# Transformer layer on 8 cores: the residual loaded by ScalarE's queue and partly added in PSUM, norms split by halves, first feed-forward links on half the columns

## The edit

The residual rows are loaded by ScalarE's DMA queue in groups 2 and 3, instead of SyncE's after the last rotation. For tile 0's first half and tile 1's second half TensorE adds them to the projection's bank, as a product with 65536 times the identity; the norm takes these halves from PSUM, with its epsilon scaled alike. Tile 0's second half is added by VectorE, tile 1's first half by ScalarE and GpSimd. Tile 0 is normalised by ScalarE and tile 1 by VectorE, in halves, here and at the end of the kernel. The sums of the last group's probabilities are made before its values, in another bank; VectorE instead of GpSimd makes the low half of the last attention output; the last passes of the projection are reordered; fewer idle matmuls are issued. First links wait for the first half of the columns, and the scheduler places the group sums later.

```diff
@@ -134,10 +134,12 @@
-IDLE_FIRST, IDLE_ROWS, IDLE_BIAS, IDLE_TURN, IDLE_GROUP = 10, {5: 5, 6: 11}, 12, (16, 5), 9
+IDLE_FIRST, IDLE_ROWS, IDLE_BIAS, IDLE_TURN, IDLE_GROUP = 10, {5: 5, 6: 11}, 12, (11, 4), 4
 WO_FROM = 4
...
 OUT_TILES = {5: (0, 1), 6: (2, 3, 4), 7: (5,)}
+RESID_FROM = 2
+RESID_BY_PE = (0, 3)
@@ -175,6 +177,7 @@
...
 SILU_TAKES, HIDDEN_TAKES, HALVES_TAKE, SUMS_TAKE = 3.5, 3.85, 10.5, {"act": 6.9, "dve": 3.85}
+SECOND_HALF = 14.0
 LEAST_RATIO, LEAST_SCALE = 2.0 ** -40, 1e-30
@@ -242,7 +245,7 @@
...
         if not grouped:
-            found.append((0, 1, 2.5, ("group_sums", 0, 0)))
+            found.append((SECOND_HALF, 1, 2.5, ("group_sums", 0, 0)))
         for i in range(IT):
@@ -340,6 +343,9 @@
...
         power = sb("power", [P, 1], F32)
+        wide = sb("wide", [P, 1], F32)
+        centre = sb("centre", [P, 2], F32)
+        ident_wide = sb("ident_wide", [P, P], F32)
         v = sb("v", [P, BLOCKS, KV], F32)
@@ -382,8 +388,8 @@
...
         silu, hidden = ([view(k_stack, (2 * a + n) * 2 * T, T, F32) for n in range(2)] for a in range(2))
-        resid_part = [view(k_stack, (4 + 2 * n) * 2 * T, 2 * T, F32) for n in range(2)]
-        final_part = resid_part
+        final_part = [view(k_stack, (4 + 2 * n) * 2 * T, 2 * T, F32) for n in range(2)]
+        resid_part = final_part[0]
         scale_size, scale_max = view(rope_stage, 0, SCALES, F32), view(rope_stage, 2 * SCALES, 2 * IT + NT, F32)
@@ -391,6 +397,7 @@
...
         bias_t = bank[7][:, :].bitcast(F16)
+        last_sums = bank[7][:, 0:T]
@@ -584,14 +592,14 @@
...
             for t in range(TILES):
-                sp.dma_start(y[:, t, :], d["x_own"][t * P:(t + 1) * P, :]).then_inc(resid_in, 16)
                 for kt in range(2):
                     load_wo(WO_RING + 2 * t + kt)
-            for t in range(TILES):
-                for h in range(2):
-                    sp.wait_ge(normed, TILES + t + 1)
-                    half = slice(512 * h, 512 * (h + 1))
-                    sp.dma_start(d["out"][t * P:(t + 1) * P, half], y[:, t, half]).then_inc(stored, 16)
+            for h in range(2):
+                half = slice(512 * h, 512 * (h + 1))
+                sp.wait_ge(normed_act, 2 + h + 1)
+                sp.dma_start(d["out"][0:P, half], y[:, 0, half]).then_inc(stored, 16)
+            sp.wait_ge(normed_dve, 4)
+            sp.dma_start(d["out"][P:2 * P, 512:HID], y[:, 1, 512:HID]).then_inc(stored, 16)
             sp.wait_ge(stored, 16 * 2 * TILES)
@@ -644,6 +652,7 @@
...
             nc.gpsimd.memset(power[:, :], -0.5).then_inc(pool_set, 1)
+            nc.gpsimd.memset(wide[:, :], W_SCALE * W_SCALE).then_inc(pool_set, 1)
             nc.gpsimd.memset(ones[:, :], 1.0).then_inc(pool_set, 1)
@@ -662,6 +671,10 @@
...
                     edges(g + 1)
+                if g == RESID_FROM + TILES + 1:
+                    pool.wait_ge(resid_in, 16 * TILES)
+                    part = y[:, TILES - 1, 0:512]
+                    nc.gpsimd.tensor_tensor(part, part, wide.broadcast_to([P, 512]), ALU.mult).then_inc(resid_scaled, 1)
                 if g == KV_HEADS - 2:
@@ -670,23 +683,15 @@
...
                         load_weights(k)
-            low_o(KV_HEADS - 1)
-
             def norm_power(n):
...
-            def add_residual(h):
-
-                part = y[:, TILES - 1, 512 * h:512 * (h + 1)]
-                pool.wait_ge(resid_in, 16 * TILES)
-                pool.wait_ge(resid_out, h + 1)
-                nc.gpsimd.tensor_tensor(part, part, resid_part[h], ALU.add).then_inc(resid_pool, 1)
-
-            add_residual(0)
-            norm_power(0)
-            add_residual(1)
-            norm_power(1)
+            pool.wait_ge(resid_out, 1)
+            part = y[:, TILES - 1, 0:512]
+            nc.gpsimd.tensor_tensor(part, part, resid_part, ALU.add).then_inc(resid_pool, 1)
+            for t in range(TILES):
+                norm_power(t)
             for k in range(FIRST_PAIRS, PAIRS):
@@ -806,19 +811,28 @@
...
                         cast_z()
+                    if u == 4 and RESID_FROM <= g < RESID_FROM + TILES:
+                        t = g - RESID_FROM
+                        act.dma_start(y[:, t, :], d["x_own"][t * P:(t + 1) * P, :]).then_inc(resid_in, 16)
+                    if u == 4 and g == RESID_FROM + TILES:
+                        copy(ident_wide[:, :], ident32[:, :], scale=W_SCALE * W_SCALE).then_inc(ident_set, 1)
                     if u == 3 and g == 2:
...
                     high_wo(2 * (g + 1 - WO_FROM))
+            act.wait_ge(pool_set, 4)
+            nc.scalar.activation(silu[0][:, 0:1], nothing[:, 0:1], ACT.Silu)
             high_o(KV_HEADS - 1)
-            for h in range(2):
-                n = 2 * (TILES - 1) + h
-                act.wait_ge(out_proj, n + 1)
-                copy(resid_part[h], bank[O_BANKS[n]][:, :], scale=1.0 / (W_SCALE * W_SCALE)).then_inc(resid_out, 1)
-            act.wait_ge(pool_set, 3)
-            nc.scalar.activation(silu[0][:, 0:1], nothing[:, 0:1], ACT.Silu)
-
+            def norm_first(n, halves_):
+                act.wait_ge(centre_set, n // TILES + 1)
+                for h in range(2):
+                    nc.scalar.activation(y[:, 0, 512 * h:512 * (h + 1)], halves_[h], ACT.Identity, bias=centre[:, n // TILES:n // TILES + 1],
+                                         scale=rstd[:, n:n + 1]).then_inc(normed_act, 1)
+
+            act.wait_ge(out_proj, 3)
+            copy(resid_part, bank[O_BANKS[2]][:, :]).then_inc(resid_out, 1)
+            norm_first(0, (bank[O_BANKS[0]][:, :], y[:, 0, 512:HID]))
             for t in range(TILES):
@@ -868,15 +882,19 @@
...
                 copy(final_part[h], final_bank(h, TILES - 1)[:, :], scale=1.0 / S_SCALE).then_inc(final_out, 1)
+            norm_first(TILES, (y[:, 0, 0:512], y[:, 0, 512:HID]))
+            act.wait_ge(normed_dve, 3)
+            act.dma_start(d["out"][P:2 * P, 0:512], y[:, 1, 0:512]).then_inc(stored, 16)
...
         def _(pe):
-            def product(out, lhs, rhs, tiles=range(KT)):
+            def product(out, lhs, rhs, tiles=range(KT), begins=True):
...
                     a, c = PARTS[n]
-                    return nc.tensor.matmul(out, lhs(a, kt), rhs(c, kt), start=(kt == 0 and n == 0), stop=(kt == KT - 1 and n == len(PARTS) - 1))
+                    return nc.tensor.matmul(out, lhs(a, kt), rhs(c, kt), start=(begins and kt == 0 and n == 0),
+                                            stop=(kt == KT - 1 and n == len(PARTS) - 1), skip_group_check=not begins)
                 return [lambda kt=kt, n=n: one(kt, n) for kt in tiles for n in range(len(PARTS))]
@@ -975,19 +993,34 @@
...
                 if g == 0:
-                    pe.wait_ge(pool_set, 3)
+                    pe.wait_ge(pool_set, 4)
                     pe.wait_ge(rope_read, ROPE_AT["q", AHEAD] + 1)
-                for to, lhs in ((o_psum, lambda b: v[:, b, HD * g:HD * (g + 1)]), (sum_psum, lambda b: ones[:, :])):
+                def over_keys(to, lhs):
                     for b in range(BLOCKS):
...
                                                     start=(b == 0), stop=True, skip_group_check=True)
-                last.then_inc(pv_done, 1)
+                    return last
+
+                if g == KV_HEADS - 1:
+                    pe.wait_ge(bias_in, 2 * KV_HEADS)
+                    over_keys(last_sums, lambda b: ones[:, :]).then_inc(sums_ready, 1)
+                    over_keys(o_psum, lambda b: v[:, b, HD * g:HD * (g + 1)]).then_inc(pv_done, 1)
+                else:
+                    over_keys(o_psum, lambda b: v[:, b, HD * g:HD * (g + 1)])
+                    over_keys(sum_psum, lambda b: ones[:, :]).then_inc(pv_done, 1)
...
                 return product(bank[O_BANKS[n]][:, :], lambda a, kt: ot[a][:, kt, t * P:(t + 1) * P],
-                               lambda a, kt: wo[a][:, kt, h * 512:(h + 1) * 512], tiles)
+                               lambda a, kt: wo[a][:, kt, h * 512:(h + 1) * 512], tiles, begins=n not in RESID_BY_PE)
+
+            def residual(n):
+
+                t, h = divmod(n, 2)
+                for part in (0, T):
+                    nc.tensor.matmul(bank[O_BANKS[n]][:, part:part + T], ident_wide[:, :], y[:, t, 512 * h + part:512 * h + part + T],
+                                     start=(part == 0), stop=False, skip_group_check=True)
@@ -1025,11 +1058,17 @@
...
                     pe.wait_ge(rope_read, len(ROPES))
+                    if g == OUT_FROM:
+                        pe.wait_ge(resid_in, 16 * TILES)
+                        pe.wait_ge(ident_set, 1)
+                        residual(2 * TILES - 1)
                     beside += output(2 * TILES - 1, OUT_TILES[g])
...
                         pe.wait_ge(s_read, UNITS * KV_HEADS)
-                        for n in range(2 * TILES - 1):
+                        residual(0)
+                        for n in range(1, 2 * TILES - 1):
                             beside += output(n, range(KT - 2))
```

(125 more changed lines are left out.)

## The program it belongs to

```python
x = hidden_states                                  # (4, 512, 1024) f32
x = layernorm(x + attention(x, wq, wk, wv, wo))    # 32 heads, 8 kv heads, rope, head dim 32
x = layernorm(x + ffn(x))                          # inner size 3584
# attention: causal; a key is allowed in the first 128, the last 128, or in the 8 chunks of 16 with the largest maxima
# layernorm(x) = (x - mean) / sqrt(var + 1e-5)
# ffn: int32 weights, (w - zero) * scale in groups of 128 rows;  down(silu(x @ gate) * (x @ up))
```

## Baseline

| Of the profile of before | |
|---|---|
| Spans of the 8 cores | 331.2 to 340.5 us |
| Busy share of the span: TensorE, VectorE, ScalarE, GpSimd | 91%, 76%, 65%, 28% |
| Chain that ended last, by engine | PE 63%, DMA 17%, DVE 7%, POOL 3%, ACT 1% |
| `row_inv` and `inv_turned`: transpose, reciprocal, transpose (DVE, L1263 to L1265) | 0.45, 0.20, 0.45 us |
| low half of the last attention output (POOL, L633) | 0.66 us |
| statistics of one half (DVE, L1355) | 0.68 us |
| norm of a whole tile (DVE, L1364) | 0.81 and 1.66 us |
| copy of a projection bank (ACT, L717) | 0.6 us |
| high half of one bank (ACT, L717), low half (DVE, L1383) | 0.55, 0.65 us |
| transposes of one bank (PE, L1069) | 0.55 us |
| transposes of tile 1 start, end | 163.33, 164.42 us |
| idle matmuls after them (PE, L895) | 9, 0.23 us each |

### One profiled run, no edit

The page is one execution under the profiler, slowest core; times in us unless marked ns, Lnnn a source line. Parts: engine busy times, 40 slices in busy tenths (PEclk is TensorE's granted clock), DMA queues, the critical chain, the costliest instruction groups (busy, mean ns, idle before and its releaser), DMA issues.

```text
span 340.5 us, 7214 instructions; the slowest of 8 cores (331.2 to 340.5 us)
## 1 busy us (share of the span) xinstructions
PE 308.5 (91%) x2824; PEld 235.9 (69%) x2824; DVE 260.4 (76%) x551; ACT 221.7 (65%) x511; POOL 97.0 (28%) x135
## 2 busy tenths in 40 slices
PE   7978896698998878999999999999999999999990
PEld 2534774476775545454788888888888888888880
DVE  2779377467999957967688787888888888888765
ACT  4764332144568767213399998898888888888850
POOL 4004810156346414404303022121223131212313
PEclk9999999799999989999999999999999999999997
DMA  7989653303556481999799957378667854000003
GB/s 185 291 257 281 158 159 105 101 16 64 195 167 93 116 312 26 182 163 182 123 163 175 167 123 146 65 165 162 117 115 164 174 101 100 2 1 2 2 0 123
DMA packets 17839, 44.64 MB, mean 131 GB/s; under 512 B 2306, under 2 KB 10242, under 8 KB 15958
## 3 DMA queue, kind: packets, MB, share of 16 engines
q0 software_dynamic: 2016, 22.02, 35.4%
q1 hardware_dynamic: 15790, 22.16, 23.3%
HBM read 63.23 MB, written 2.97 MB: 194 GB/s over the span
## 4 chain that ended last, share of the span: by engine, by line
PE 63%; DMA 17%; DVE 7%; SPq 5%; POOL 3%; issue 2%; ACT 1%; POOLq 0%; ACTq 0%
PE bank L1106 29%; PE bank L1119 14%; PE bank L879 7%; DMA q_turned<-rope_stage 5%; DMA k_turned<-rope_stage 3%; PE bank L983 3%; SPq L521 2%; DMA w_in<-w_second 2%; DMA q_stack<-q_turned 2%; DMA w_in<-w_first 2%; PE bank L1127 2%; PE bank L1089 2%; DMA edge_diag<-edge 1%; PE bank L938 1%; PE bank L964 1%
## 5 line engine op out<-in xcount | busy, mean ns | idle before, releaser
L1404 DVE TENSOR_TENSOR bank<-bank,scales_in_sbuf 128x512 f32<-128x512 f32 x174 | 120.8, 698 | 28.6 <-PE bank L1106 16.9
L841 ACT ACTIVATE bank<-bank,scales_in_sbuf 128x256 f32<-128x256 f32 x316 | 128.3, 444 | 21.9 <-PE bank L1106 13.5
L1106 PE MATMUL bank<-q_stack,x_space 128*128 128x256 f16 x384 | 52.5, 273 | 0.1
L697 POOL CAST rope_stage<-k_stack 128x256 f16<-128x256 f32 x28 | 11.0, 394 | 120.6 <-PE bank L1119 101.8
L800 ACT ACTIVATE x_space<-bank 128x512 f32<-128x512 f32 (+2 forms) x48 | 24.4, 525 | 26.4 <-PE bank L967 16.8
L1106 PEld LDWEIGHTS bank<-q_stack,x_space 128*128 128x128 f16 x384 | 36.2, 98 | 6.2 <-DVE bank L1404 0.4
L1106 PE MATMUL bank<-q_stack,wq_space 128*128 128x256 f16 x256 | 36.0, 272 | 0.0
L879 PE MATMUL bank<-x_space,wq_space 128*128 128x256 f16 x192 | 28.5, 281 | 2.0 <-DVE wq_space L1187 1.9
L1229 DVE TENSOR_REDUCE chunk_max<-bank 128x32 f32<-128x512 f32 x32 | 21.3, 684 | 9.7 <-PE bank L940 9.6
L1106 PEld LDWEIGHTS bank<-q_stack,wq_space 128*128 128x128 f16 x256 | 24.2, 98 | 3.7
L1119 PE MATMUL bank<-rope_stage,x_space 128*128 128x256 f16 x192 | 25.9, 273 | 0.0
(11 more groups left out here) (128 smaller groups left out, 547.6 us busy)
## 6 DMA issues: line engine op xcount, KB each, us to landing
x_space<-w POOLq DMA_DIRECT2D x6, 1536.0 KB, 16.5
wq_space<-w POOLq DMA_DIRECT2D x4, 1536.0 KB, 12.4
w_in<-woT SPq DMA_DIRECT2D x8, 512.0 KB, 6.5
slot_space<-w POOLq DMA_DIRECT2D x2, 1536.0 KB, 11.8
kv_space<-w POOLq DMA_DIRECT2D x2, 1536.0 KB, 13.0
w_in<-w_late SPq DMA_DIRECT2D x8, 320.0 KB, 5.6
x_space<-xT SPq DMA_DIRECT2D x8, 256.0 KB, 5.5
w_in<-w_second SPq DMA_DIRECT2D x8, 256.0 KB, 6.6
```

Of the source, the lines that this page charges most:

```text
L697: nc.gpsimd.tensor_copy(hs[0][i % HALVES], hidden[i % 2]).then_inc(h_hi, 1)
L841: last = nc.scalar.activation(part, part, ACT.Copy, scale=by[:, half:half + 1])
L1106: last = nc.tensor.matmul(halves[chain(i)][:, half, :], weights(i)[:, half * HID + g * P:half * HID + (g + 1) * P], x1s[a][:, g, :], start ...
L1404: nc.vector.tensor_tensor(halves[b], halves[b], over_tokens(by), ALU.mult).then_inc(dve_took, 1)
```

## On the chip

The edit saved 0.79% of the run time.

The change made the kernel faster: 339.41 us (median of 15 runs, 336.85 to 342.90) against 342.15 us (median of 15 runs) of before on the same chip. The ratio of the two is 0.9921, with a 95% interval of 0.9892 to 0.9951: 2.7 us less, between 1.7 and 3.7.

What follows compares the result with a forecast made beforehand. TensorE was taken as the limit around the passage and in the feed-forward loop. The sum was -1.9 (passage) + 0.45 + about 0.1 (residual products) = -1.35 us, so 341.4 us, range 339.6 to 343.2.

Steps and rivals of the forecast that it cites:

- The passage from the last values to the first feed-forward link: Between the last group's value matmuls and the feed-forward loop: shrinks from 14.8 to 12.9 us, by 1.9 us.
- the power of tile 0: GpSimd's step in tile 0's norm (0.56 us), queued behind its add: ends 7.8 us after the values end.
- the last half norm: VectorE's two half norms of tile 1, with one low half between them: end 11.4 us after the values end.
- the second low half: Ends 12.1 us after the values; last transposes and four idle matmuls then hold TensorE until +12.9.
- The sums ahead of the values: Last attention group: 1.2 us of transposes and reciprocal move under the value matmuls, buying little beside TensorE's 24 output passes.
- Two residual products: TensorE, 512 columns each: 0.45 us beside the last group on the path, the earlier one mostly hidden (about 0.1).
- The residual's transfers are only a risk: Transfers and copies could delay the attention groups; with products paid in full and bank waits, 343.6 us.
- The tail: End of the kernel: norms are split, but the second power still leads; no gain within 0.3 us.

## Afterwards

### Why the prediction was wrong

The kernel became 0.8% faster (2.7 us, 1.7 to 3.7), twice the 1.35 us that were forecast. **The main cause is the step that the sum left out: the residual's load no longer stands ahead of a weight load of the output projection.** The kernel before with only that moved, the loads issued by ScalarE in groups 2 and 3, ran at 0.9925 of before (0.9895 to 0.9955), with group 7 and every later stage unchanged; the whole change at 0.9921 and, in a second comparison, 0.9903. The rest of the change gives 2.1 us in the passage and 0.3 in the tail, and pays 1.2 of them back.

1. *The passage from the last values to the first feed-forward link shrinks by 1.9 us, to 12.9.* Right: 15.1 to 13.0 us in the mean of eight cores. Its inner times held as well: the power of tile 0 was forecast to end at +7.8 us and ended at +7.6, the second at +9.7 and +9.5, the last half norm at +11.4 and +11.4. One did not: the second low half was forecast for +12.1, with the idle matmuls as what holds the first link, and ended at +12.6, and it was what the link's weight load waited for (0.26 us). Of the 2.1 us, 1.1 belong to the first links' wait for half of the columns, as with the wait for all of them the passage was 14.1 us. The other 1.0 us are what is left for the norms by halves with two residual halves in PSUM and fewer idle matmuls; the idles alone gave 0.2 to the kernel before, and the norms were not tried alone.

2. *The sums ahead of the values buy little, as TensorE has 24 projection passes to do in any case.* Right, and it was nothing: with values and sums in the old order and the low half on GpSimd again, but the last passes in their new order, the passage was 13.0 us. The transposes and the reciprocal stood in the chain of waits of before with 1.2 us, but of those the chain held only the 0.25 us for which TensorE stood idle behind its first twelve passes.

3. *Two residual products cost 0.45 us each, and 0.55 in sum.* Wrong by a factor of two. The price came from a row of 16 f32 records in 1.78 us, read as 16 products of 128 columns. The code at that line issues eight: an f32 matmul is recorded twice. 512 columns then cost 0.89 us by the same row, and 0.94 were measured at group 7, plus 0.3 visible in group 5; without the two products the stages were 1.2 us shorter. The Trainium skill, "FP8 and Floating Point Precision", section "TensorE Precision Notes", says that a true FP32 product makes four passes through the array. The trace agrees: 512 columns at 2.4 GHz four times are an estimated 0.85 us, and 0.94 to 0.97 were seen.

4. *The residual's transfers are only a risk.* This step failed, with the wrong sign: the sum put the moved loads at nothing. The rows that it rested on began at 130.00 us, when both loads had landed. In group 5 a load of 512 KB went out directly ahead of the fifth weight load, and the second one shortly behind it. ScalarE waited for that weight load (5.05 us on the slowest core), its bias copies stood behind the cast of it, and TensorE stood idle for 2.04 us behind the copies. With the residual loaded earlier, the cast starts 5.2 us after the last issue of q_stack instead of 6.9 us (means of six profiles and of two), and the next exponentials follow the cast at about 5 us in either case. These 1.8 us are not all gained: in their new place the loads delay the last rotation by 1.5 us, so the risk that the prediction named is there too. What counts is the core that waited longest. With the load moved alone (6 executions against 13 of before) the spans fell by 1.0 us in the mean of the cores and by 2.2 us on the slowest, and the kernel's time goes by the slowest.

5. *The tail stays within 0.3 us.* It lost 0.3: 13.0 to 12.7 us. The second power still leads it; two normalised halves now go out on two queues, and what of that gives the 0.3 was not tried alone.

Sum of what was measured: -2.1 (passage) - 0.3 (tail) + 1.2 (products) = -1.2 us without the load. With it, -2.2 us in the mean of the cores, where the second comparison measured -2.1, and -3.4 on the slowest, where it measured -3.2. That -1.2 lies so near to the forecast -1.35 is in part luck: the products cost 0.65 us more than forecast, and passage and tail gave 0.5 more. Part of the distance to the forecast time is also that before itself was 342.15 us in 15 runs, against the 342.76 of the three runs that it started from.

Is it the queue or the moment? No run here tells the two apart, nor the first of the two loads from the second. Of the 1.9 us by which the lag fell with the load alone, SyncE's issue of the residual ahead of the weight load is 0.48 us (115.22 to 115.70), and the weight load itself took 4.3 us from issue to landing instead of 5.8 (means of eight cores). The Trainium skill, "DMA: Bandwidth & Descriptors", section "Issuing engines are not separate DMA queues", says that transfers started by different engines run on the same 16 DMA engines and interleave, and that issuing from several saves only the sequencer's time. By that rule the earlier moment, not ScalarE's queue, gives the 1.4 us of the transfer; that the loads, on ScalarE's queue, delay a rotation on SyncE's agrees with it. The earlier moment was not tried by itself.

### What to carry to other kernels

When a change moves a transfer, look at what was queued behind it in its old place, look the same way at what it now stands beside in its new place, and follow the delayed transfer's consumer to the path: here an engine that the chain of waits does not name stood still for 5 us behind it. Compare the slowest core and the mean of the cores apart, as one edit can move them by 2.2 and 1.0 us. Price f32 matmuls by their columns in the code and the time from the first to the next instruction, and not by the number of records. Ahead of shortening a chain of small steps, count the work that the busiest engine has to do over the same time anyway.

### What was not expected of the hardware

- An f32 matmul stands in the trace as two weight loads and two matmul records: two matmuls of 256 columns as x4 in 0.97 us, eight of 128 columns as x16 in 1.78 us. An f32 transpose stands there once: the 16 of L1069 in before are recorded as x16.
- The granted clock stayed at 1.00 through the passage and into the loop with 4 idle matmuls ahead of the first link as with 9, and with 11 and 4 ahead of the transposes as with 16 and 5, on all eight cores of the kernel before with fewer of them. On core 7 TensorE had been busy for 18.73 us of the 20 around the first link.
- It did fall between groups 5 and 6: on the slowest core of before to 0.50 for 3.4 us, 0.5 us after the 2.04 us for which TensorE stood idle had ended.
